# Six ring slots over the QKV weights, ring loads on another queue, and piece subtraction on GpSimd

## The diff under test

Six of the twelve ring slots get memory that holds the QKV weights in the first block, and are loaded by SP at the beginning of the last batch's attention. The other six slots and the up weights are loaded by GpSimd's queue; so are the refills, which wait for a signal of ScalarE at the end of an expert. Column biases come transposed from the host and are loaded in the first block. GpSimd does the subtraction of the halves and adds the output biases, in `between`, after it has squared a chunk of the next batch; the steps of the halves are others.

```diff
+        EARLY = 6
+        SHARED_SLOT = EARLY - 1
+        early = sbt("early", [P, EARLY * 4 * LC * BLK], F32R)
+        def load_slot(eng, ring_slot, k, done):
+            eng.dma_start(ring_slot.rearrange("p w s n -> p (w s n)").bitcast(F32),
+                          split_dram[:, 2 * k + 2:2 * k + 4, :, :].rearrange("p w s n -> p (w s n)")).then_inc(done, 16)
...
-            w_qkv = pair("w_qkv", [P, KC, 3 * D])
+            w_qkv = [early[:, i * KC * 3 * D:(i + 1) * KC * 3 * D].rearrange("p (c n) -> p c n", c=KC) for i in range(2)]
...
-            HALF_STEPS = [(12, 18)] + [(0, 4, 8, 11, 15, 19)] * (NB - 1)
+            HALF_STEPS = [(9, 13)] + [(1, 4, 7, 10, 13, 16)] * (NB - 1)
...
                 for b in range(NB):
+                    if b == NB - 1:
+                        sp.wait_ge(e_qkv, 6 * NB)
+                        sp.wait_ge(d_split, 16 * (2 + 2 * (EARLY - 1)))
+                        load_slot(sp, ring_early[:, SHARED_SLOT], -1, d_ws)
+                        for k in range(EARLY - 1):
+                            load_slot(sp, ring_early[:, k], k, d_early)
                     for s in HALF_STEPS[b]:
                         store_half(half_at[b, s])
...
+                def half_lo(u):
+                    pool.wait_ge(a_half, u + 1)
+                    pool.tensor_tensor(half_split[:, 1, :], half_src[:, u % 2, :], half_split[:, 0, :].bitcast(F32),
+                                       ALU.subtract).then_inc(p_half, 1)
+                def between(b, n):
...
+                    if n < TB:
+                        pool.wait_ge(v_xs, TB * (b + 1))
+                        pool.wait_ge(a_ssx, TB * (b + 1))
+                        bias(b * TB + n)
+                    for s in HALF_STEPS[b]:
+                        if n * HG <= s < (n + 1) * HG or (n == 3 and s >= 4 * HG):
+                            half_lo(half_at[b, s])
...
                             pool.tensor_tensor(q, q, g_b, ALU.mult).then_inc(p_gq, 1)
+                        if b >= 1:
+                            between(b - 1, n)
...
-                        if (b, s - 1) in half_at:
-                            half_lo(half_at[b, s - 1])
...
                 load_gh(0)
-                sp.dma_start(ring_t[:, SHARED_SLOT, :, :, :].bitcast(F32), split_dram[:, 0:2, :, :]).then_inc(d_ws, 16)
-                with nc.allow_non_contiguous_dma(reason="columns of biases"):
-                    sp.dma_start(sb1_col[:], a["s_b1"].rearrange("(c p) -> p c", p=P)).then_inc(d_b1, 16)
                 load_gh(1)
-                load_blocks(sp, 0, B0[2])
-                with nc.allow_non_contiguous_dma(reason="columns of biases"):
-                    sp.dma_start(b1_col[:], a["e_b1"].rearrange("(c p) -> p c", p=P)).then_inc(d_misc, 16)
...
                 load_gh(2)
                 load_gh(3)
-                load_blocks(sp, B0[2], RING - 1)
-                sp.dma_start(w_up_t[:].bitcast(F32), split_dram[:, NHALF - LC:NHALF, :, :]).then_inc(d_up, 16)
...
-                    if e >= 1:
-                        k0 = RING - 1 if e == 1 else RING + B0[e - 1]
-                        k1 = min(RING + B0[e], NEB)
-                        if k0 < k1:
-                            sp.wait_ge(e_y, first[e] * 2 + Y0)
-                            load_blocks(sp, k0, k1)
...
                 scatter(pool, NB - 1)
+                load_blocks(pool, EARLY, RING)
+                pool.dma_start(w_up_t[:].bitcast(F32), split_dram[:, NHALF - LC:NHALF, :, :]).then_inc(d_up, 16)
+                pool.wait_ge(e_y, Y0)
+                load_blocks(pool, EARLY - 1, EARLY)
+                for e in range(1, E):
+                    k0, k1 = RING + B0[e - 1], min(RING + B0[e], NEB)
+                    if k0 < k1:
+                        pool.wait_ge(a_expert, e)
+                        load_blocks(pool, k0, k1)
...
+                    act.activation(told[:, e + 1:e + 2], ident[0:1, 0:1], ACT.Copy).then_inc(a_expert, 1)
```

More of the change, by code:

```diff
@@ L97, in adaln_moe_program @@
         gh_tok = sbt("gh_tok", [P, TB, L])
+        KX = 2 * E + 1
+        b1_col = sbt("b1_col", [P, NEB * HB])
+        sb1_col = sbt("sb1_col", [P, HB])
         before = sbt("before", [P, P], BF16)
@@ L104, in adaln_moe_program, with expert_of @@
         picked_slot = sbt("picked_slot", [P, 2, TB, E])
+        EARLY = 6
+        SHARED_SLOT = EARLY - 1
+        early = sbt("early", [P, EARLY * 4 * LC * BLK], F32R)
+        ring_early = early[:].rearrange("p (r w s n) -> p r w s n", r=EARLY, w=2, s=2)
+        d_misc, d_ws, d_early, d_we = sem("d_misc"), sem("d_ws"), sem("d_early"), [sem(f"d_we{e}") for e in range(E)]
+        MISC = 2
+        def load_slot(eng, ring_slot, k, done):
+            eng.dma_start(ring_slot.rearrange("p w s n -> p (w s n)").bitcast(F32),
+                          split_dram[:, 2 * k + 2:2 * k + 4, :, :].rearrange("p w s n -> p (w s n)")).then_inc(done, 16)
+        def expert_of(k):
+            return next(e for e in range(E) if B0[e] <= k < B0[e + 1])
         v_step = Sem(sem("v_step"))
@@ L150, in pair @@
                 return sb(name + "_hi", shape, F32R), sb(name + "_lo", shape, F32R)
-            w_qkv = pair("w_qkv", [P, KC, 3 * D])
+            w_qkv = [early[:, i * KC * 3 * D:(i + 1) * KC * 3 * D].rearrange("p (c n) -> p c n", c=KC) for i in range(2)]
+            assert 2 * KC * 3 * D == EARLY * 4 * LC * BLK
             w_out = pair("w_out", [P, KC, D])
@@ L240, in adaln_moe_program @@
             e_core, v_core, e_ghT, a_ghT = sem("e_core"), sem("v_core"), sem("e_ghT"), sem("a_ghT")
-            d_half, a_half, v_half, d_split = [sem("d_half0"), sem("d_half1")], sem("a_half"), sem("v_half"), sem("d_split")
+            d_half, a_half, p_half, d_split = [sem("d_half0"), sem("d_half1")], sem("a_half"), sem("p_half"), sem("d_split")
             d_bias, p_bias = sem("d_bias"), sem("p_bias")
@@ L331, in load_half @@
                     if u >= 2:
-                        sp.wait_ge(v_half, u - 1)
+                        sp.wait_ge(p_half, u - 1)
                     sp.dma_start(half_src[:, u % 2, :], halves[u]).then_inc(d_half[u % 2], 16)
                 def store_half(u):
-                    sp.wait_ge(v_half, u + 1)
+                    sp.wait_ge(p_half, u + 1)
                     sp.dma_start(split_dram[:, u, :, :], half_split[:].bitcast(F32)).then_inc(d_split, 16)
@@ L342, in _ @@
                 sp.dma_start(bias_out[:, 1, :], a["core_b"].partition_broadcast(P)).then_inc(d_bias, 16)
+                sp.dma_start(b1_col[:], a["e_b1"]).then_inc(d_misc, 16)
+                sp.dma_start(sb1_col[:], a["s_b1"]).then_inc(d_misc, 16)
                 sp.wait_ge(p_const, P_ZEROS)
@@ L375, in _, with bias @@
                 pc.inc(pool.memset(v_tok[:, :, :, DH:VW], 1.0))
+                def half_lo(u):
+                    pool.wait_ge(a_half, u + 1)
+                    pool.tensor_tensor(half_split[:, 1, :], half_src[:, u % 2, :], half_split[:, 0, :].bitcast(F32),
+                                       ALU.subtract).then_inc(p_half, 1)
+                def bias(i):
+                    pool.tensor_tensor(resid[:, i, :], resid[:, i, :], bias_out[:, 0, :], ALU.add).then_inc(p_bias, 1)
+                def between(b, n):
+                    if n == 0 and b == 0:
+                        pool.wait_ge(d_bias, 32)
+                        pool.tensor_tensor(bias_out[:, 0, :], bias_out[:, 0, :], bias_out[:, 1, :], ALU.add).then_inc(p_bias, 1)
+                        pool.wait_ge(p_bias, 1)
+                    if n < TB:
[5 more added lines that the diff above has]
+                            half_lo(half_at[b, s])
                 g_b = gqk[:].unsqueeze(1).to_broadcast([P, HEADS, DH])
@@ L392, in _ @@
                             pool.tensor_tensor(q, q, g_b, ALU.mult).then_inc(p_gq, 1)
+                        if b >= 1:
+                            between(b - 1, n)
                     if b >= 2:
                         scatter(pool, b - 2)
[L395 to L403, removed]
+                for n in range(4):
+                    between(NB - 1, n)
                 scatter(pool, NB - 2)
@@ L643, in norm @@
                                           ALU.mult).then_inc(v_norm, 1)
[L645 to L648, removed]
                 def row_max(b, h):
@@ L1012, in pair, with ring_slot @@
                 return sb(name + "_hi", shape, F32R), sb(name + "_lo", shape, F32R)
-            KX = 2 * E + 1
             QB = 2
             acc = sb("acc", [P, NT, L])
-            ring_t = sb("ring", [P, RING, 2, 2, LC * BLK], F32R)
-            ring = ring_t[:, :, :, 0, :], ring_t[:, :, :, 1, :]
-            SHARED_SLOT = RING - 1
+            ring_late = sb("ring_late", [P, RING - EARLY, 2, 2, LC * BLK], F32R)
+            def ring_slot(r):
+                return ring_early[:, r] if r < EARLY else ring_late[:, r - EARLY]
             ghT_f = sb("ghT_f", [P, 2, QB * LC * SEQ])
@@ L1028, in adaln_moe_program @@
             y_slots = sb("y_slots", [P, 2, L])
```

(44 more changed lines are left out.)

## The computation

```python
# x: 8 x 256 x 512; the scale and shift of the norm come from cond
o = attention(rms_norm(x) * (1 + scale) + shift)      # 16 heads of 32, q and k normalised
y = o + o @ W_out
h = y @ down_w + down_b                               # 512 -> 256
probs = softmax(y @ router_w + router_b - cost)       # 8 experts, top 2
for k in range(2):                                    # the one-hot mask of the k-th choice
    out += gate[k] * sum_e(gelu(gelu(h * mask_e) @ w1_e + b1_e) @ w2_e + b2_e)
out += 0.1 * (gelu(gelu(h) @ shared_w1 + shared_b1) @ shared_w2 + shared_b2)
out = out @ up_w + up_b
x = x + out + (gelu(y) @ core_w + core_b)             # experts' hidden sizes 256 to 1024
```

## Where the time went without the edit

| what | value |
|---|---|
| median of three executions | 919.26 us |
| the profiled execution, its time and span | 921.63 us, span 919.9 us |
| PE busy | 791.2 us (86%) |
| DVE, ACT, POOL busy | 595.4, 411.1, 150.9 us |
| granted PE clock, mean of the span | 0.946 |
| from 200 to 300 us: PE busy, granted clock | 94.41 us, 1.00 |
| from 660 to 700 us: PE busy, granted clock | 18.06 us of 40, 0.74 |
| POOL's tensor_tensor on 128x512 (L386), each | 1.094 us |
| VectorE's subtraction for a half (L647), each | 0.686 us |
| a 1 MB ring load, median from issue to landing | 10.1 us |

### One profiled run, no edit

How to read it: one execution, slowest core, us unless ns; L and a number is a source line. 1 busy time by engine, 2 the same in 40 slices (tenths; PEclk the granted TensorE clock), 3 DMA queues, 4 the chain that set the end, 5 groups by cost and what they waited for, 6 DMA issues and landing times. The chain is left out here.

```text
span 919.9 us, 15143 instructions
## 1 busy us (share of the span) xinstructions
PE 791.2 (86%) x5521; PEld 713.5 (78%) x5521; DVE 595.4 (65%) x1333; ACT 411.1 (45%) x732; POOL 150.9 (16%) x145
## 2 busy tenths in 40 slices
PE   4769899999999999999999998865637979999698
PEld 4658888888888888888888887765637969999664
DVE  2676758868877877877877857646413425544487
ACT  2473465455455455555455454432313424443211
POOL 0212302032032031031131130021000000000274
PEclk9978999999999999999999998997868979999889
DMA  6449103303303302302212203229936552211155
GB/s 223 174 158 310 59 24 103 104 36 103 104 35 104 104 35 98 108 37 100 100 42 95 102 34 114 81 72 300 415 109 211 200 183 69 69 46 34 46 175 169
DMA packets 56352, 107.78 MB, mean 117 GB/s; under 512 B 12361, under 2 KB 32218, under 8 KB 53474
## 3 DMA queue, kind: packets, MB, share of 16 engines
q1 hardware_dynamic: 47498, 93.05, 29.0%
q0 software_dynamic: 3072, 8.39, 2.7%
q10 hardware_dynamic: 5720, 5.51, 1.7%
HBM read 59.23 MB, written 47.71 MB: 116 GB/s over the span
## 5 line engine op out<-in xcount | busy, mean ns | idle before, releaser
L886 PE MATMUL ps_pv<-v_rows,att 128*128 128x96 f32 x1024 | 132.7, 274 | 5.6 <-ACT att L471 5.2
L886 PEld LDWEIGHTS ps_pv<-v_rows,att 128*128 128x128 f32 x1024 | 126.1, 193 | 7.3 <-issue 7.3
L652 DVE TENSOR_REDUCE rowmax<-ps_s 128x2 f32<-128x512 f32 x128 | 88.2, 690 | 40.2 <-PE ps_s L842 39.8
L471 ACT ACTIVATE att<-ps_a 128x512 f32<-128x512 f32 x128 | 76.3, 596 | 71.4 <-PE ps_a L867 71.3
L775 PE MATMUL ps_mm<-w_qkv_hi,xt_hi 128*128 128x512 f32 x180 | 83.2, 462 | 16.0 <-DVE xt_lo L586 8.6
L1398 PE MATMUL ps_s<-ring,hid_hi 128*128 128x256 f32 x440 | 88.2, 298 | 9.4 <-DVE hid_lo L1270 9.4
L386 POOL TENSOR_TENSOR sq<-qkraw 128x512 f32<-128x512 f32 x32 | 35.0, 1094 | 307.4 <-ACT qkraw L449 307.4
L1268 DVE CAST hid_hi<-hid_f 128x256 fp32r<-128x256 f32 x118 | 34.3, 291 | 74.2 <-ACT hid_f L1197 73.0
L1398 PEld LDWEIGHTS ps_s<-ring,hid_hi 128*128 128x128 f32 x440 | 72.3, 202 | 10.9 <-issue 6.3
L1189 POOL DMA_INDIRECT ghT_hi<-y_scratch,y_idx x32 | 33.3, 1040 | 252.2 <-issue 251.9
L777 PE MATMUL ps_mm<-w_qkv_hi,xt_lo 128*128 128x512 f32 x180 | 72.9, 405 | 0.0
(11 more groups left out here) (269 smaller groups left out, 2010.5 us busy)
## 6 DMA issues: line engine op xcount, KB each, us to landing
split_scratch<-half_split SPq DMA_DIRECT2D x44, 512.0 KB, 2.9
ring<-split_scratch SPq DMA_DIRECT2D x21, 1024.0 KB, 10.1
half_src<-in_e_w SPq DMA_DIRECT2D x40, 256.0 KB, 3.3
y_scratch<-gh_tok SPq DMA_DIRECT2D x1, 6400.0 KB, 22.8
y_scratch<-y_slots ACTq DMA_DIRECT2D x21, 256.0 KB, 2.1
gh_tok<-slots_scratch SPq DMA_DIRECT2D x21, 256.0 KB, 2.6
resid<-in_x SPq DMA_DIRECT2D x8, 512.0 KB, 7.2
out<-resid SPq DMA_DIRECT2D x16, 256.0 KB, 2.2
```

The lines of the kernel that those rows point to most:

```text
L471: act.activation(att[:, h % 4, :], b_a[h % 2][:], ACT.Exp).then_inc(a_exp, 1)
L652: dve.tensor_reduce(rowmax[:, (h // HG) % 2, :, h % HG], b_s[h % 2][:].rearrange("p (t k) -> p t k", t=TB), AX.X, ALU.max).then_inc(v_max, 1)
L886: mm = pe.matmul(b_pv[:, o:o + PVW], att[:, h % 4, k * SEQ + t * P:k * SEQ + (t + 1) * P], v_rows[:, k, h * VW:h * VW + PVW], start=k == 0 ...
```

## Timing with the edit

Change in run time: +5.6%.

The kernel became slower: 971.69 us (967.58 to 975.10) against 919.61 us (four executions of each), ratio 1.0559 with a 95% interval of 1.0512 to 1.0607. The profiled executions span 971.0 and 919.9 us, 51.1 us apart, and are cut here at the moments at which SP stores a batch's last features (ght_scratch).

The account below looks back on a forecast made before the run. TensorE was taken to bound the attentions and SP's queue the stretch from about 616 to 760 us. Sum: 919 - 38 + 13 = 894 us, between 878 and 911 us 8 times in 10.

Parts of the forecast that it names:

- The cost in the attentions: In the attentions, GpSimd's late subtractions delay the store and ScalarE's exponentials; TensorE stands 1 to 2 us per batch: 8 us.
- my worst case: ScalarE's waits reach TensorE in full, 5 to 6 us in each of seven attentions, the last loses 10: about 926 us.
- its high piece at step 7: In the attentions, about 6 us from the chunk's eviction at step 7, against steps near 3 us; ScalarE's exponentials come late.
- The last attention: Six 1 MB loads precede the first half's store in SP's queue, some 15 us; about 5 us reach TensorE.
- The mixture: Between about 616 and 760 us SP's queue, not TensorE, bounds the kernel; gains there together 38 us.
- the wait before the first expert tile: In the mixture, TensorE's 18.8 us wait before the experts' first input tile: some 16 us expected back.
- the two waits at the shared expert: In the mixture, TensorE's 7.5 and 6.1 us for the shared expert's features and what follows: 8 of 13.6 us back.
- later tiles and an output store: In the mixture, waits at later tiles and the 7.80 us at an output store: 10 us expected back.
- for the clock: In the mixture, TensorE, idle less, runs less at a clock of 0.74: 4 us expected back.
- VectorE's relief: Relief of VectorE from the subtractions, 0.686 us a half, is off the path; no gain counted.

## Looking back

### Why the prediction was wrong

I forecast 894 us, 25 us faster; it came to 971.69 us, 52 us slower.

The main cause of the slowdown is the order of GpSimd's program. For each split half of a weight it subtracts the low piece only after it has waited for, and worked on, a chunk of the next batch's projection that comes up to three steps after the high piece. The store of the half follows the subtraction, and ScalarE, which has one buffer, cannot write the next high piece before the store has landed. ScalarE waited 136.3 us on such stores against 12.6 us before, and TensorE waited for ScalarE. With nothing changed but that order (each subtraction before the wait for the later chunk) the kernel took 880.77 us in place of 971.69: 91 us. With the order left wrong but two buffers it took 885.30 us. GpSimd's work behind the chunks and its steps, put alone into the kernel before, made that 989.67 us (one execution).

**The cost in the attentions: right mechanism, wrong size. This is the step that failed.** I saw the chain (chunk, subtraction, store, ScalarE's next high piece, TensorE) and put it at 1 to 2 us a batch, 8 us in all. The six middle batches became 68.3 us longer. Even my worst case, 5 to 6 us a batch, fell short: with GpSimd's subtractions in the order of ScalarE's steps the six took 396.2 us in place of 485.3, so order cost 14.9 us a batch. The term was mis-sized in two ways.
- I priced one wait of ScalarE, that of its high piece at step 7 for the store before it: about 6 us from the chunk's eviction, of which 1 to 2 reach TensorE. That one came out near (7.2 us, 308.1 to 315.2; 1.18 us at TensorE, which ran at the low clock for part of it), but there were four waits: 7.49 us at step 4, 6.67 at step 7, and 1.76 and 3.76 later, 19.7 us in all. That of step 4 I had not counted at all, though GpSimd has four operations (298.1 to 303.0 us) between the chunk and the store; it held TensorE up for 2.46 us, and the last one for 2.72. Over six batches ScalarE waited 117.4 us for the store, and TensorE 44.0 us for ScalarE, against 3.9 us with the order right.
- I gave the clock no cost here. After the first pause it was 0.66 for 10 us, and 0.92 over the batch; the same 474 matmuls took 71.27 us and not 64.16. Half of the 14.4 us between these two batches (80.6 and 66.2 us) is clock, the other half TensorE's standing: 9.3 us against 2.0.

By the Trainium skill, "TensorE: Matmul & The Clock Gate", Part 1, an idle TensorE goes to 1.2 GHz and comes back only after work. In this trace the clock fell where TensorE was idle only briefly: the 0.66 follows a stretch of 4.90 busy us in 7 with a pause of 2.46 us, and after 8.06 busy us in 10 the clock is at 1.00 again.

**The last attention: 5 us forecast, 16.2 measured.** SP's queue had six 1 MB ring loads ahead of a half's store, and that store landed after 13 us, as I had reckoned (15). In the measured kernel ScalarE waited 12.6 us at once and TensorE 9.0 us, where I had let 5 through; and the clock of the batch was 0.76 against 0.92, which I had put at nothing. With the subtractions in the right order the last batch took 74.6 us in place of 78.2; with the ring loads behind the last half as well it took 65.0, and the kernel 868.92 us. So the loads cost 9.6 of the 16.2 us, the order 3.6, and 3 us are left open.

**The mixture: 38 us forecast, 27.0 measured.** Direction and cause were right. Of the wait before the first expert tile, 18.8 us, I forecast 16 back and 11.8 came; of the two waits at the shared expert, 7.5 and 6.1 us, I forecast 8, but the first did not move, and all waits for the hidden pieces together fell by 7.2 us; at later tiles and an output store I forecast 10, and waits for later tiles fell by 4.0, as one of them still took 8.84 us to land beside ring loads; for the clock I forecast 4, and TensorE's matmuls became 4.3 us shorter.

**VectorE's relief and the biases: put at nothing, and they were worth something.** With the order right, the kernel took 880.77 us with the subtraction on GpSimd and 896.18 us with it on VectorE, though GpSimd needs 1.27 us for one and VectorE 0.69. How much of these 15.4 us is VectorE's relief and how much GpSimd's earlier place stays open: VectorE subtracted one step after the high piece, GpSimd mostly at once. And moving the biases, which I gave no term, was worth 1.4 us a batch in the kernel before (909.91 us alone). With both, and the order right, six batches take 396.2 us where they took 417.0 before; in the measured kernel that is hidden under the 89 us of the order.

The sum in spans is: 68.3 and 16.2 us lost, 6.4 gained in the first batch and 27.0 in the mixture, 51.1 us slower. With the biases moved alone the first batch gained 2.0 us; where the other 4.4 come from was not tried.

### What to carry to other kernels

When work moves to another engine, read that engine's program in order: what does it wait for ahead of the moved work, and who waits behind? Count every such wait in one round of the pipeline, not only the one that comes to mind. Where TensorE runs at full clock, price a pause with the slow matmuls that follow it; here they cost as much again. A second buffer takes most of the harm out of a late store. A large load put ahead of a small transfer in one queue delays everybody who waits for the small one; putting the large load behind it takes that away.

### What the runs showed of the hardware

GpSimd's adds on SBUF held up a two-input subtraction of VectorE. VectorE's subtraction of 128x512 takes 0.68 us alone, but up to 3.72 us in the kernel before, where GpSimd's two adds (2.54 us) ran at the same time; with the adds moved, the two subtractions of a batch together took 1.48 us. The adds themselves took 1.27 us each, as GpSimd's subtractions do. The Trainium skill, "SBUF — State Buffer", section "SBUF: two separate sides", has the two engines share a port pair as an exclusive lock, which fits. By that section the one that starts first has the pair for its whole instruction; in the trace VectorE's recorded start (329.40 us) is before the adds' (330.02 us), and yet its subtraction ended at 333.12 us, 0.56 us behind the second add, as if it had waited for both of them. GpSimd's scatter (323.78 us), also running beside VectorE's subtraction, did not lengthen it.
